# Expert and mixing units issued in twos, first loads reordered, weight folds moved behind the first projection

**Profile.** How to read it: one execution, slowest core, us unless ns; L and a number is a source line. 1 busy time by engine, 2 the same in 40 slices (tenths; PEclk the granted TensorE clock), 3 DMA queues, 4 the chain that set the end, 5 groups by cost and what they waited for, 6 DMA issues and landing times.

```text
span 1450.5 us, 17104 instructions
## 1 busy us (share of the span) xinstructions
PE 1233.5 (85%) x6098; PEld 496.1 (34%) x6098; DVE 969.0 (67%) x982; ACT 620.3 (43%) x883; POOL 470.8 (32%) x253
## 2 busy tenths in 40 slices
PE   6957799997995778999798678999889676999986
PEld 2213233235532223333542223332453232333354
DVE  2499865664549996566455899567646599856663
ACT  0263443346335344344625443533551644353365
POOL 3249830013006991002200799000210099700040
PEclk9979999999997999999999799999999889999999
DMA  8334411230003441232001344023200134302310
GB/s 237 118 122 140 161 59 61 88 85 5 15 8 127 157 147 44 71 93 74 2 15 47 116 151 154 15 91 94 54 1 15 61 131 164 111 29 82 89 39 15
DMA packets 58916, 119.40 MB, mean 82 GB/s; under 512 B 9779, under 2 KB 27091, under 8 KB 58323
## 3 DMA queue, kind: packets, MB, share of 16 engines
q1 hardware_dynamic: 58226, 113.99, 24.6%
q10 hardware_dynamic: 608, 4.34, 1.0%
HBM read 113.04 MB, written 5.26 MB: 82 GB/s over the span
## 4 chain that ended last, share of the span: by engine, by line
PE 56%; DVE 13%; POOL 10%; ACT 9%; issue 6%; DMA 4%; SPq 1%; POOLq 0%; DVEq 0%; ACTq 0%
PE ps L713 9%; PE ps L690 8%; PE ps L705 8%; DVE scratch L1239 6%; POOL scratch L492 6%; PE ps L573 4%; PE ps L559 4%; PE ps L642 4%; DVE scratch L1228 3%; PE ps L874 2%; PE ps L620 2%; PE ps L586 2%; DMA scratch<-c_rows 2%; DMA decayT<-in_decayT 2%; ACT work L1002 1%
## 5 line engine op out<-in xcount | busy, mean ns | idle before, releaser
L492 POOL TENSOR_TENSOR scratch<-scratch 128x1024 f32<-128x1024 f32 x124 | 291.5, 2371 | 335.4 <-DVE scratch L1239 335.4
L642 PE MATMUL ps<-scratch,consts 128*128 128x512 f32 x512 | 257.3, 636 | 15.6 <-POOL scratch L492 15.3
L506 POOL TENSOR_TENSOR scratch<-scratch,rmax 128x1024 f32<-128x1024 f32 x32 | 60.9, 1904 | 553.7 <-DVE rmax L1350 549.1
L992 ACT ACTIVATE ps<-steps,vec 128x1024 f32<-128x1024 f32 x128 | 143.0, 1117 | 195.2 <-DVE scratch L1239 193.2
L1239 DVE TENSOR_TENSOR_SCAN scratch<-ps,scratch 128x1024 f32<-128x1024 f32 x100 | 225.5, 2278 | 0.5
L1275 DVE TENSOR_TENSOR scratch<-scratch,ps 128x1024 f32<-128x1024 f32 x108 | 131.9, 1221 | 112.9 <-issue 77.7
L620 PE MATMUL ps<-bc,pick 128*128 128x512 bf16 x256 | 86.2, 422 | 119.6 <-DVE scratch L1228 76.7
L1038 ACT ACTIVATE scratch<-ps 128x1024 f32<-128x1024 f32 x108 | 108.9, 1023 | 163.5 <-PE ps L690 163.5
L642 PEld LDWEIGHTS ps<-scratch,consts 128*128 128x128 f32 x512 | 101.6, 204 | 135.9 <-issue 92.1
L690 PE MATMUL ps<-h_odd,w 64*128 64x512 f32 x512 | 142.4, 643 | 3.8 <-ACT scratch L1038 3.8
L1228 DVE TENSOR_TENSOR scratch<-steps,ps 128x1024 f32<-128x1024 f32 x100 | 122.1, 1221 | 35.1 <-PE ps L620 29.2
(11 more groups left out here) (201 smaller groups left out, 1550.0 us busy)
## 6 DMA issues: line engine op xcount, KB each, us to landing
scratch<-c_rows SPq DMA_DIRECT2D x128, 512.0 KB, 3.7
xc<-gate_rows SPq DMA_DIRECT2D x96, 128.0 KB, 3.0
zs<-gate_rows SPq DMA_DIRECT2D x96, 128.0 KB, 3.0
steps<-routed_table SPq DMA_DIRECT2D x128, 64.5 KB, 1.9
decayT<-in_decayT SPq DMA_DIRECT2D x8, 512.0 KB, 17.2
work<-in_table ACTq DMA_DIRECT2D x1, 2064.0 KB, 14.2
routed_table<-work SPq DMA_DIRECT2D x1, 2064.0 KB, 8.0
w<-in_w ACTq DMA_DIRECT2D x4, 512.0 KB, 21.1
```

Source lines behind the costliest of these rows:

```text
L492: pool.tensor_tensor(hc_slot(k), hs_slot(k), c_slot(k), ALU.mult).then_inc(sem["hc_ready"], 1)
L642: m = mm(ps[:, 6 + c, :], ident, hc_slot(k)[:, c * CH:(c + 1) * CH], start=(n == 0), stop=(n == NS - 1))
L992: act.activation(banks(dA_bank(k)), dt[:, k // NS, :], ACT.Exp, scale=v("A", k % NS))\
```

**Starting point.**

| What | Number |
|---|---|
| time, median of 3 | 1457.11 us (1455.63 to 1458.35) |
| profiled execution | 1452.33 us, span 1450.5 us |
| TensorE busy | 1233.5 us (85%), mean granted clock 0.95 |
| VectorE busy | 969.0 us (67%) |
| chain that ended last | TensorE 56%, VectorE 13%, GpSimd 10%, ScalarE 9%, DMA 4% |
| expert multiply (L1275, VectorE) | 1221 ns each |
| gated input (L1286, VectorE) | 684 to 686 ns each (median) |
| expert steps L690, L705, L713 in that chain | 8%, 8%, 9% of the span |
| decay matrix (L364) in that chain | 2% of the span |
| routed table, from issue to landing | 14.2 us |

**Computes.**

```python
# x: 8 x 1024 tokens x 64, worked on in 4 pairs of batches
q, k, v = x @ Wq + bq, x @ Wk + bk, x @ Wv + bv
scores  = einsum('btd,bsd->bts', q, k)
h = prelu(einsum('bts,bsd->btd', d_gamma * scores, v) @ Wo + bo)   # decay mixing, 1024 x 1024 d_gamma
h = layernorm(h + mamba(h))          # conv, 16-state scan, gate
h = layernorm(h + moe(h))            # 16 experts of hidden 128, top-2 gates:
#   sum_e gate_e * (silu(h @ w1_e) * (h @ w2_e)) @ w3_e, every expert for every token
h = layernorm(h + window_attention(h))
h = layernorm(h + routed_ffn(h))     # 2 layers of weights picked per batch of 64 tokens
```

**Modification.** The mixing loop issues two score steps and then two value steps. The expert loop does its first 10 units as before and the other 22 in twos: one `first`, two `second`, one `first`, two `expert_out`. SyncE issues x first, then the two projection weights, then the decay matrix; the other small loads go to ScalarE's queue; the table and expert weights are issued by ScalarE once the last part of the decay matrix has landed. TensorE projects q and k of the first pair before the folds. The wait for the table's store moves from the end of the mixing to the places that overwrite the table's tile.

```diff
+GROUPED = 10
...
@@ -351,17 +353,14 @@
         @block.sync
         def _(sp):
 
+            sp.dma_start(xT[:, :], i["x_first"]).then_inc(sem["x_loaded"], 16)
             sp.wait_ge(zeroed, 1)
             for dst, src in [(wq_bd[0:D, 0:D], i["wq"]), (wq_bd[D:P, D:P], i["wq"]),
-                             (wk_bd[0:D, 0:D], i["wk"]), (wk_bd[D:P, D:P], i["wk"]),
-                             (vec[:, :], i["vec"]), (rows[:, :], i["rows"]),
-                             (wvT[:, :], i["wvT"]), (wo_tok[:, :], i["wo_tok"]),
-                             (sel_dt[:, :], i["sel_dt"]), (dt_wT[:, :], i["dt_wT"]), (consts[:, :], i["consts"])]:
-                sp.dma_start(dst, src).then_inc(mix_loaded, 16)
-            sp.dma_start(xT[:, :], i["x_first"]).then_inc(sem["x_loaded"], 16)
-            sp.wait_ge(zeroed, 2)
+                             (wk_bd[0:D, 0:D], i["wk"]), (wk_bd[D:P, D:P], i["wk"])]:
+                sp.dma_start(dst, src).then_inc(qk_loaded, 16)
             for s in range(NT):
                 sp.dma_start(decayT[:, s, :], i["decayT"][:, s, :]).then_inc(decay_loaded[s], 16)
+            sp.wait_ge(zeroed, 2)
             for dst, src in [
                 (in_src[0:D, :], i["in_xT"]), (in_src[D:P, :], i["in_xT"]), (in_x[:, :, :], i["taps"]), (in_z[0:D, :], i["in_zT"]), (in_z[D:P, :], i["in_zT"]), (selT[:, :], i["selT"]),
                 (pick[:, :], i["pick"]), (out_wT, i["out_wT"]), (w3, i["w3"]),
@@ -512,13 +511,15 @@
 
         @block.tensor
         def _(pe):
-            pe.wait_ge(mix_loaded, 16 * MIX_LOADS)
-
-            pe.matmul(ps[0:D, 4, 0:D], wvT[:, :], wo_tok[:, :], start=True, stop=True)
-            pe.matmul(ps[D:P, 4, 0:D], wvT[:, :], wo_tok[:, :], start=True, stop=True)
-            pe.matmul(ps[:, 5, 0:D], v("bv")[0:D].to_broadcast([D, P]), wo_tok[:, :], start=True, stop=True)
-            pe.matmul(ps[:, 6, 0:2], centre, vec[:, VEC["b_proj"]:VEC["b_proj"] + 2], start=True, stop=True)
-            pe.matmul(ps[:, 7, 0:E], sel_dt[:, :], dt_wT[:, :], start=True, stop=True).then_inc(fold_ps, 1)
+            def folds():
+                pe.wait_ge(mix_loaded, 16 * MIX_LOADS)
+                pe.matmul(ps[0:D, 4, 0:D], wvT[:, :], wo_tok[:, :], start=True, stop=True)
+                pe.matmul(ps[D:P, 4, 0:D], wvT[:, :], wo_tok[:, :], start=True, stop=True)
+                pe.matmul(ps[:, 5, 0:D], v("bv")[0:D].to_broadcast([D, P]), wo_tok[:, :], start=True, stop=True)
+                pe.matmul(ps[:, 6, 0:2], centre, vec[:, VEC["b_proj"]:VEC["b_proj"] + 2], start=True, stop=True)
+                pe.matmul(ps[:, 7, 0:E], sel_dt[:, :], dt_wT[:, :], start=True, stop=True).then_inc(fold_ps, 1)
+
+            pe.wait_ge(qk_loaded, 16 * 4)
 
             for pair in range(PAIRS):
                 mm = pe.matmul
@@ -539,6 +540,8 @@
                 for c in range(NC):
                     mm(ps[:, 2 + c, :], wk_bd[:, :], xT[:, c * CH:(c + 1) * CH], start=True, stop=True)\
                         .then_inc(sem["k_ps"], 1)
+                if pair == 0:
+                    folds()
                 pe.wait_ge(fold_sb, 1)
                 for t in range(NT):
                     m = mm(ps[:, 6 + t // 4, (t % 4) * P:(t % 4 + 1) * P], xT[:, t * P:(t + 1) * P], wvo_bd[:, :],
@@ -562,10 +565,8 @@
 
                 scores(0)
                 scores(1)
-                for n in range(UNITS):
+                def values(n):
                     c, s = divmod(n, NT)
-                    if n + 2 < UNITS:
-                        scores(n + 2)
                     pe.wait_ge(sem["masked"], at(pair, "masked", n + 1))
                     pe.wait_ge(sem["vw_sb"], at(pair, "vw_sb", 2))
                     for g in range(2):
@@ -573,6 +574,13 @@
                         m = mm(ps[half, 4 + c, :], vw[:, s, half], scratch[:, n % 4, g * CH:(g + 1) * CH],
                                start=(s == 0), stop=(s == NT - 1))
                     m.then_inc(sem["retained"], 1)
+
+                for n in range(0, UNITS, 2):
+                    for k in (n + 2, n + 3):
+                        if k < UNITS:
+                            scores(k)
+                    values(n)
+                    values(n + 1)
 
 
                 pe.wait_ge(loaded, 16 * LOADS)
@@ -758,21 +766,29 @@
                 pe.wait_ge(sem["gatesT_sb"], at(pair, "gatesT_sb", 1))
                 spread_gate(0)
                 spread_gate(1)
-                for j in range(FFN_UNITS + 1):
-                    if j + LEAD < FFN_UNITS:
-                        first(j + LEAD)
-                    if j < FFN_UNITS:
-                        second(j)
-                    if j == NORM_EARLY:
-                        norm(1, range(NN // NC))
+                for j in range(GROUPED):
+                    first(j + LEAD)
+                    second(j)
                     if j:
                         expert_out(j - 1)
                     if j + 2 < GATE_ROWS:
                         spread_gate(j + 2)
                     if j in (1, 2):
                         whole_rows(j - 1)
-                    if j == ATT_EARLY:
+                for j in range(GROUPED, FFN_UNITS, 2):
+                    if j + LEAD < FFN_UNITS:
+                        first(j + LEAD)
+                    second(j)
+                    second(j + 1)
+                    if j + LEAD + 1 < FFN_UNITS:
+                        first(j + LEAD + 1)
+                    if j == NORM_EARLY:
+                        norm(1, range(NN // NC))
+                    expert_out(j - 1)
+                    expert_out(j)
+                    if j == ATT_EARLY - 1:
                         att_inputs(0)
+                expert_out(FFN_UNITS - 1)
                 norm(1, range(NN // NC, NN))
 
 
@@ -890,20 +906,30 @@
         @block.scalar
         def _(act):
 
+            for dst, src in [(vec[:, :], i["vec"]), (wvT[:, :], i["wvT"]), (wo_tok[:, :], i["wo_tok"]),
+                             (consts[:, :], i["consts"]), (sel_dt[:, :], i["sel_dt"]), (dt_wT[:, :], i["dt_wT"]),
+                             (rows[:, :], i["rows"])]:
+                act.dma_start(dst, src).then_inc(mix_loaded, 16)
             act.wait_ge(mix_loaded, 16 * MIX_LOADS)
-            for dst, src in [(wsT, i["wsT"]), (table, i["table"])]:
-                act.dma_start(dst, src).then_inc(table_loaded, 16)
-            for m, name in enumerate(("w1", "w2")):
-                for a in range(2):
-                    act.dma_start(w12[D * a:D * a + D, m].rearrange("p (a e) h -> p a (e h)", a=2), i[name]).then_inc(w12_loaded, 16)
-            act.wait_ge(fold_ps, 1)
             count, per = [0], ACT_CHAIN
-            act.activation(wvo_bd[0:D, 0:D], ps[0:D, 4, 0:D], ACT.Copy)
-            act.activation(wvo_bd[D:P, D:P], ps[D:P, 4, 0:D], ACT.Copy)
-            for g in range(2):
-                act.activation(vo_row[:, g * D:(g + 1) * D], ps[:, 5, 0:D], ACT.Copy)
-            act.activation(out_bias[:, :], ps[:, 6, 0:2], ACT.Copy)
-            act.activation(w_dt[:, :], ps[:, 7, 0:E], ACT.Copy).then_inc(fold_sb, 1)
+
+            def fold_copies():
+                act.wait_ge(fold_ps, 1)
+                act.activation(wvo_bd[0:D, 0:D], ps[0:D, 4, 0:D], ACT.Copy)
+                act.activation(wvo_bd[D:P, D:P], ps[D:P, 4, 0:D], ACT.Copy)
+                for g in range(2):
+                    act.activation(vo_row[:, g * D:(g + 1) * D], ps[:, 5, 0:D], ACT.Copy)
+                act.activation(out_bias[:, :], ps[:, 6, 0:2], ACT.Copy)
+                act.activation(w_dt[:, :], ps[:, 7, 0:E], ACT.Copy).then_inc(fold_sb, 1)
+
+            def large_loads():
+                act.wait_ge(decay_loaded[NT - 1], 16)
+                for dst, src in [(wsT, i["wsT"]), (table, i["table"])]:
+                    act.dma_start(dst, src).then_inc(table_loaded, 16)
+                for m, name in enumerate(("w1", "w2")):
+                    for a in range(2):
+                        act.dma_start(w12[D * a:D * a + D, m].rearrange("p (a e) h -> p a (e h)", a=2), i[name]).then_inc(w12_loaded, 16)
+
             for pair in range(PAIRS):
                 count[0] = 0
 
@@ -945,6 +971,9 @@
                     act.wait_ge(sem["q_ps"], at(pair, "q_ps", c + 1))
                     act.activation(q_tok[:, c * CH:(c + 1) * CH], ps[:, c, :], ACT.Identity, bias=v("bq"))\
                        .then_inc(sem["q_sb"], 1)
+                if pair == 0:
+                    fold_copies()
+                    large_loads()
                 for c in range(NC):
                     act.wait_ge(sem["retained"], at(pair, "retained", NT * (c + 1)))
                     act.activation(y_pos[:, c * CH:(c + 1) * CH], ps[:, 4 + c, :], ACT.Relu,
@@ -1009,6 +1038,8 @@
                 log_dt(0)
                 first_parts(1)
                 decay(0)
+                if pair == 0:
+                    act.wait_ge(sem["stored"], 16)
                 dt_above(1)
                 dt_size(1)
```

(7 more changed lines are left out.)

**Outcome.** Change in run time: -2.6%.

The kernel after takes 1418.27 us (median of 4 runs, 1415.54 to 1420.11) against 1456.37 us of the kernel before in the same set: a ratio of 0.9736, interval 0.9714 to 0.9757, or 38.1 us less.

A forecast was written before the change was run, and what follows sets the result against it. TensorE was taken to bound both regrouped loops, the decay matrix the first pair's mixing. Savings of 7.5 (mixing), 10 (experts) and 12.5 us (first pair) summed to 30 us, giving 1427 us, range 1418 to 1438.

The forecast's parts named there:

- a change between 64-row and 128-row matmuls costs 0.18 us: Mixing: a score and a value step take 2.07 us, not 1.71, so each switch of matmul shape costs about 0.18 us.
- 7.5 us from the mixing of three pairs: Mixing loop, last three pairs: twos remove 14 of 27 changes, 2.5 us a pair, with nothing new waiting on VectorE.
- 10 us from the experts: Expert loop, four pairs: twos save 0.36 us on each of 7 groups, 2.5 us a pair; last four groups nothing.
- 12.5 us in the first pair: First pair's mixing: decay matrix loaded ahead arrives in time; scores start at 17.3 us, values end at 47.2, 12.5 less.
- sum: all on the path: Whole kernel: savings of 7.5, 10 and 12.5 us add to 30 us, all shortening the run.
- The feared loss: Late table holds back GpSimd's convolution weights and expert groups stall 1 us each, making 1465 us; slower given 0.02.

**Why the prediction was half right: the loops about as forecast, a further 10 us from outside them.**

The kernel became 38.1 us faster (1456.37 to 1418.27 us); the forecast was 30 less, 1427 us, and the time fell just inside the lower end of the range of 1418 to 1438. It took two misses of opposite sign to get there: the changed parts gave 2 us less than forecast, and the time fell by 10 us more than they gave.

**Main cause.** 27.9 of the 38.1 us stand in the start of the first pair, the regrouped loops and, with 0.5 us, attention. Mixing fell from 32.46 to 30.04 us in pairs 2 to 4 (7.3), gate and experts from 111.2 to 109.01 in each pair (8.8), and the first pair's mixing ended at 48.65 and not 59.97 us (11.3). Put alone into the kernel before, the parts gained 9.4 (new order of first loads and folds), 8.1 (mixing in twos) and 10.6 us (experts in twos), 28.1 together. About 10 us more appear only with all three.

**Step "a change between 64-row and 128-row matmuls costs 0.18 us": right.** Two expert units went from 5.85 to 5.50 us when two of four changes were dropped. With the two output steps of a group set apart again, and so four changes, a group took 6.13 us, of which 0.28 is a wait for ScalarE's SiLU: 5.85 again. In the mixing, where this was not tested apart, 14 changes fewer gave 2.42 us a pair, 0.17 each. The rows show tiles of 64*128 and 128*64, so rows and columns change together, and which of them costs is not shown. The Trainium skill, "TensorEngine Tiling (Array Packing)", Key Properties, says that changing the tiling mode drains TensorE; a price of about 0.18 us at each change agrees with that.

**Step "7.5 us from the mixing of three pairs": right**, 7.3. VectorE never became the limit there: its multiplies waited for TensorE.

**Step "10 us from the experts": a little too much.** It is 8.8 us, 2.2 a pair and not 2.5. The seven groups with a first step gave 0.35 us each, as forecast. The last four groups, taken at no saving, lose about 0.26 us together (22.39 us and not 22.13 from their first second step to the last output, first pair): in one of them TensorE stands idle for 0.46 us ahead of its next second step, until VectorE's gated input is done, and that group takes 4.52 us and not 4.14.

**Step "12.5 us in the first pair": right in kind, 1.2 us too much.** (By its own terms, the first mixing ending at 47.2 and not 59.97 us, it was 12.8.) The wait for the decay matrix did vanish: the new order of loads alone brought the first mixing from 40.32 to 32.46 us, the twos the rest to 30.04. The table's own wait for the matrix matters little: with table and expert weights issued at once VectorE waited 0.59 us, and the first pair lost about 1.75 us to a later ScalarE. What was off is the start of the scores, put at 17.3 us, 18.61 in the trace. With the folds behind the projection TensorE was idle for 1.12 us before the value projection, and the granted clock then was 0.50, so that this projection took 3.59 us where it took 1.95 before. In the kernel with the output steps apart, whose start is the same code, the clock was 1.00 there, the projection took 2.05 us and the scores started at 16.37.

**Step "sum: all on the path", the one that failed.** The sum took every stage that the diff leaves alone as fixed, at no gain. The scan varied between 140.4 and 143.0 us over the traces with the same code, the feed-forward stage between 17.8 and 21.7 us (23.2 to 27.2 in the last pair). In the feed-forward stage it is TensorE's granted clock. With its input stretch at 1.00 (2.4 GHz) that stretch took 5.03 us, at 0.50 (1.2 GHz) 7.86. Before it fell, in the second pair after, TensorE had been busy for 0.23 us of 2; in the third pair it was busy for 0.00 us of 2 and the clock stayed at 1.00. Sixteen matmuls a pair, whose result nothing reads, in the gaps of the kernel before brought it to 1.00 in every pair and the stage to 17.8 us (23.24 in the last), and the whole from 1453.29 to 1447.3 us with nothing else changed. The Trainium skill, "TensorE: Matmul & The Clock Gate", What's actually happening, says that the throttled clock is the default and activity releases it; the trace with these matmuls agrees, at 1.00 in all four pairs. The mean granted clock was 0.954 to 0.960 in the timed runs after, 0.944 to 0.950 in those of before and 0.946 to 0.951 with one part alone.

So what is shown is that the clock sets the feed-forward stage's length. That it makes up the whole 10 us is not shown: the profiled executions have 4.3 us in scan and feed-forward, and the scan was not tested by an experiment. An estimate from repeated runs of one kernel would fit: after, the run at a mean clock of 0.960 took 1415.54 us and those at 0.954 took 1420.11 and 1419.55; before, 0.950 went with 1451.07 and 0.944 with 1459.54. That is 0.8 to 1.4 us for 0.001, so 7 to 13 us for the 0.009 between the means of the two kernels (0.956 and 0.947). It goes together and is no proof: the kernel with the output steps apart was 5.4 us faster than before, where its start, loops and attention gave 11.4, at a mean clock of 0.948 in both. Why the full change, and not each part, meets the higher clock stays open too.

**The feared loss did not come.** The convolution weights were ready on GpSimd at 39.02 + 1.27 = 40.29 us and wanted at 48.59. The 1465 us put on that loss, a late table together with 1 us of stall in each expert group, cannot be worked out from the terms given for it.

**What to carry to other kernels.**

Order a TensorE stream so that steps of the same tile shape stand together, and price it from the trace: the distance between starts less the step's length in a run of equals. Before regrouping, look for the waits that a group newly meets: two output steps apart cost a wait of 0.28 us a group, and the groups without a third kind of step won nothing. Where a kernel has short stages with idle TensorE, hold the stages that a change doesn't touch against each other first; cheap matmuls in the gaps gave 6.0 us here, nearly as much as a regrouped loop (7.3 and 8.8 us).

**What was not expected of the hardware.**

An idle of 1.12 us, after 7.6 us of work, was followed by 3 us at half clock in the start of the kernel after; with the outputs apart the same code had the same idle and kept 1.00, so the idle alone does not decide it. Windows of TensorE, after and with the outputs apart:

```profile
14.00:15.00 1.00, 0.00 (x0) 0.97 1.00 401
15.00:18.00 3.00, 2.91 (x13) 0.50 1.08 355
```

```profile
14.00:15.00 1.00, 0.61 (x5) 1.00 1.04 426
15.00:18.00 3.00, 3.00 (x21) 1.00 1.08 344
```

The 1.00 that the profile gives for the first microseconds does not fit the steps' lengths. Timeline after, the first projection of q in the first pair:

```profile
6.38 3.78 PE L537 MATMUL ps<-bc,wq_bd 128*128 128x512 f32 x4 [6.38 <-DMA wk_bd<-in_wk]
```

It took 3.78 us at a granted clock of 1.00, and the same step of the second pair, also at 1.00, took 1.88. By its length TensorE ran there as at 0.50, so part of the 7.6 us of work was at the lower level too.

And with the two output steps apart, a slower expert loop came with 14.3 us more in stages with the same code, so a change of 19 us showed as 31.
